# Layer 1 keys as three rounded passes from one parted context buffer, with turned queries copied crosswise

## The diff under test

The keys' weights and the context columns are each kept as a rounded high part and a rounded rest, and the keys are the sum of three products (high x high, high x rest, rest x high). There is one such buffer of columns where there were two in full precision, so the columns of the next batch are written only when all keys of the present one are made. ScalarE writes the high part of both halves and VectorE subtracts it for the rest; before, each engine copied one half. Both goes of transposes now stand behind the keys of step q + 1, and the average is cut into chunks 0 to 3 and 4 to 8 around the second. GpSimd makes the two parts of the weights once. The second product of the queries is gone: ScalarE copies the straight queries to the other 32 partitions with the sign, and the latents' keys move from n = 5 to n = 7 of a tile. Buffers are laid out anew, and the loads of the weights follow another order.

```diff
     def context_columns(b, kk):                                  # ScalarE
-        act.wait_ge(k.p4_cT, 2 * (2 * b + kk) + 2)
-        act.activation(k.ctxT_buf[b % 2][:, kk, BANK:2 * BANK], TP[1], ACT.Copy).then_inc(k.a4_cT, 1)
+        for hf in range(2):
+            act.wait_ge(k.p4_cT, 2 * (2 * b + kk) + hf + 1)
+            if b and kk == 0:
+                act.wait_ge(k.p4_K, 8 * b)
+            act.activation(k.ctxT_hl4[0][:, kk, hf * BANK:(hf + 1) * BANK], TP[hf], ACT.Copy).then_inc(k.a4_cT, 1)
+
+    def turned_queries(t, ps):
+        act.wait_ge(k.v4_q, 2 * t + 2)
+        for h in range(2):
+            for u in range(2):
+                at, to = h * S + (1 - u) * 32, h * S + u * 32
+                m = act.activation(k.q_bd4[to:to + 32, 1, :, :, h * S:(h + 1) * S],
+                                   ps[at:at + 32, :].rearrange("p (m b q) -> p m b q", m=M4, b=BT), ACT.Copy,
+                                   scale=1.0 - 2.0 * u)
+        m.then_inc(k.a4_qkl, 1)
...
     def context_columns(b, kk):                                  # VectorE
-        dve.wait_ge(k.p4_cT, 2 * (2 * b + kk) + 1)
-        dve.tensor_copy(k.ctxT_buf[b % 2][:, kk, 0:BANK], TP[0]).then_inc(k.v4_cT, 1)
+        for hf in range(2):
+            cols = slice(hf * BANK, (hf + 1) * BANK)
+            dve.wait_ge(k.a4_cT, 2 * (2 * b + kk) + hf + 1)
+            dve.tensor_tensor(k.ctxT_hl4[1][:, kk, cols], TP[hf], k.ctxT_hl4[0][:, kk, cols],
+                              ALU.subtract).then_inc(k.v4_cT, 1)
...
-            if m_ == 2 and b + 1 < B:
-                context_columns(b + 1, 0)
...
             weights4(q)
             if q + 1 < 8 * T:
                 keys4(q + 1, 0)
                 keys4(q + 1, 1)
...
             if m_ == 2 and b + 1 < B:
+                context_columns(b + 1, 0)
                 context_columns(b + 1, 1)
...
             if t < T - 1 and n == 7:
-                queries4(t + 1, TP)
+                queries4(t + 1, TP[0])
...
     def keys4(q, half):                                          # TensorE
         for kk in range(KD):
-            m = pe.matmul(KPS[:, cols], k.w_k4[:, kk, m_ * P:(m_ + 1) * P], k.ctxT_buf[b % 2][:, kk, cols],
-                          start=kk == 0, stop=kk == KD - 1)
+            for w, c in PASSES:
+                m = pe.matmul(KPS[:, cols], k.w_k4_hl[w][:, kk, m_ * P:(m_ + 1) * P], k.ctxT_hl4[c][:, kk, cols],
+                              start=kk == 0 and w + c == 0, stop=kk == KD - 1 and w == 1)
...
-            if more:
-                context_columns(b + 1, 0)
...
                 keys4(q + 1, 0)
                 keys4(q + 1, 1)
...
-            if more:
-                pe.wait_ge(k.v4_cT, 2 * b + 3)
-                pe.wait_ge(k.a4_cT, 2 * b + 3)
...
             if more:
-                context_columns(b + 1, 1)
+                context_columns(b + 1, 0)
...
-            if t < T - 1 and n == 5:
-                latent_keys(t + 1, TP[0])
             if t < T - 1 and n == 7:
-                queries4(t + 1, TP)
-            if q >= 2:
+                queries4(t + 1, TP[0])
+                latent_keys(t + 1, TP[1])
+            if more and q >= 2:
+                average4(q // 2 - 1, 0, range(0, KC // 2))
+            if more:
+                pe.wait_ge(k.v4_cT, 4 * b + 6)
+                context_columns(b + 1, 1)
+            if more and q >= 2:
+                average4(q // 2 - 1, 0, range(KC // 2, KC + 1))
+            if not more and q >= 2:
                 average4(q // 2 - 1, n % 2)
```

More of the change, by code:

```diff
@@ L92, in semaphores @@
         signal(n) for n in ("v3_angle", "a3_trig", "p3_mm", "a3_sq", "v3_sum", "a3_root", "v3_x"))
[L94 to L97, removed]
+    k.d_g4, k.g4_made, k.g5_zero, k.v4_var, k.a4_sd, k.v4_rows = (
+        signal(n) for n in ("d_g4", "g4_made", "g5_zero", "v4_var", "a4_sd", "v4_rows"))
+    k.v4_xs, k.p4_xT, k.v4_xT, k.p4_q, k.v4_q, k.p4_kl, k.a4_qkl, k.v4_kbias = (
+        signal(n) for n in ("v4_xs", "p4_xT", "v4_xT", "p4_q", "v4_q", "p4_kl", "a4_qkl", "v4_kbias"))
     k.p4_cT, k.v4_cT, k.a4_cT, k.p4_K, k.v4_kcs, k.p4_S, k.v4_nb, k.a4_exp, k.v4_P, k.p4_T, k.v4_PT, k.a4_PT = (
@@ L142, in storage @@
     k.mask, k.ident16 = sb("mask", [P, S], dt=BF16), sb("ident16", [P, P], dt=BF16)
-    k.stats_c = sb("stats_c", [P, B * KC, 6])
     k.mean_c, k.rstd_c = sb("mean_c", [P, B * KC]), sb("rstd_c", [P, B * KC])
@@ L146, in storage @@
     k.q_bd4 = k.q_bd1[:, :, :, :].rearrange("p (a m) b q -> p a m b q", a=2)
-    k.xs4, k.turn4, k.beta4, k.kbias4 = (sb("xs4", [P, D]), sb("turn4", [P, 2]), sb("beta4", [P, KD]),
-                                         sb("kbias4", [P, M4]))
+    k.xs4, k.beta4, k.kbias4 = sb("xs4", [P, D]), sb("beta4", [P, KD]), sb("kbias4", [P, M4])
     k.w_r6, k.count6 = sb("w_r6", [P, KD, E]), sb("count6", [P, 2 * E])
@@ L204, in storage @@
         k.xs1, k.xT1 = sb("xs1", [P, D], tmp), sb("xT1", [P, KD, P], tmp)
-        k.y1 = sb("y1", [P, D], tmp)
+        k.y1, k.stats_c = sb("y1", [P, D], tmp), sb("stats_c", [P, B * KC, 6], tmp)
         k.qp1 = [halves(f"qp1_{n}", [P, KD, 2 * P], tmp) for n in range(2)]
@@ L213, in storage @@
         k.mx1, k.nb1, k.rs1, k.ri1 = (two(n + "1", [P, 1], tmp) for n in ("mx", "nb", "rs", "ri"))
-    k.w_q4, k.w_k4, k.w_v4 = (sb("w_q4", [P, 2, KD, M4 * P]), sb("w_k4", [P, KD, M4 * P]),
-                              sb("w_v4", [P, KD, M4 * P]))
-    k.rope4, k.w_o4, k.gb4 = sb("rope4", [P, 2, CTX]), sb("w_o4", [P, M4, D]), sb("gb4", [P, 4, D])
+    k.w_q4, k.w_k4 = sb("w_q4", [P, KD, M4 * P]), sb("w_k4", [P, KD, M4 * P])
+    k.w_k4_hl = halves("w_k4", [P, KD, M4 * P], ctx)
+    k.w_v4, k.rope4, k.gb4 = sb("w_v4", [P, KD, M4 * P]), sb("rope4", [P, 2, CTX]), sb("gb4", [P, 4, D])
+    k.w_o4 = sb("w_o4", [P, M4, D])
     k.raw4 = k.xn
[L220 to L224, removed]
+    k.ctx_buf = [sb("ctx_buf0", [P, KC, D])]
+    k.kl4, k.attn4 = sb("kl4", [P, M4, BT, S]), sb("attn4", [P, M4, P])
+    k.ctx_buf.append(sb("ctx_buf1", [P, KC, D]))
+    k.kcs4 = sb("kcs4", [P, 2, CTX])
+    with ExitStack() as tmp:
+        k.xT4, k.lat4 = sb("xT4", [P, KD, P], tmp), two("lat4", [P, BT, D], tmp)
+        k.ctxT_hl4 = halves("ctxT4", [P, KD, CTX], tmp)
+        k.prob4, k.probT4 = sb("prob4", [P, KEYS], tmp), two("probT4", [P, KC + 1, 2 * P], tmp)
+        k.u4 = sb("u4", [P, KD, 2 * P], tmp)
+        few = sb("few4", [P, 2, 3, 2], tmp)
+        k.mx4, k.nb4, k.rs4 = ([few[:, u, n, :] for u in range(2)] for n in range(3))
+    k.select, k.xe = sb("select6", [P, T, E * CAP]), sb("xe6", [P, KD, E * CAP])
+    k.w1_ring = [k.rope4[:, :, :], k.kcs4[:, :, :]] + \
         [k.big[:, 4096 * n:4096 * n + 2048].rearrange("p (k f) -> p k f", k=KD) for n in range(2)]
@@ L227, in storage @@
         [k.big[:, 4096 * n + 2048:4096 * n + 4096].rearrange("p (f d) -> p f d", d=D) for n in range(2)]
[L228 to L235, removed]
 def bank(k, n):
@@ L305, in sync_program @@
         sp.dma_start(k.ctx_raw[b % 2][:, :, :], ctx_rows[b]).then_inc(k.d_ctx[b % 2], 16)
-    sp.dma_start(k.turn4[:, :], g["turn4"]).then_inc(k.d_w4, 16)
     sp.dma_start(k.beta4[:, :], g["beta4"]).then_inc(k.d_w4, 16)
@@ L317, in sync_program @@
     sp.wait_ge(k.p1_S, 8 * (B - 1))
[L318 to L321, removed]
+    sp.dma_start(k.w_k4[:, :, :], rows("L1_xattn_Wkv")[:, :, 0:M4 * P]).then_inc(k.d_g4, 16)
+    sp.dma_start(k.w_q4[:, :, :], rows("L1_xattn_Wq")).then_inc(k.d_w4, 16)
     sp.wait_ge(k.p1_PV, 4 * (B - 1))
@@ L325, in sync_program @@
     sp.dma_start(k.rope4[:, :, :], g["rope4"].rearrange("c p t -> p c t")).then_inc(k.d_w4, 16)
+    sp.dma_start(k.w_v4[:, :, :], rows("L1_xattn_Wkv")[:, :, M4 * P:2 * M4 * P]).then_inc(k.d_w4, 16)
+    sp.wait_ge(k.p1_S, 8 * B)
     sp.dma_start(k.w_o4[:, :, :], rows("L1_xattn_Wo")).then_inc(k.d_w4, 16)
@@ L426, in pool_program @@
         rows(b, 1)
+    pool.wait_ge(k.d_g4, 5 * 16)
+    for kk in range(KD):
+        split(k.w_k4, *k.w_k4_hl, slice(kk, kk + 1), slice(0, M4 * P)).then_inc(k.g4_made, 1)
     pool.wait_ge(k.v1_x, T)
+    pool.wait_ge(k.g4_made, 2)
     for u in range(2):
[L431 to L434, removed]
+        pool.memset(k.lat4[u][S:P, :, :], 0.0).then_inc(k.g4_made, 1)
+        pool.wait_ge(k.g4_made, 2 * u + 3)
+        pool.memset(k.probT4[u][S:P, KC, :], 0.0).then_inc(k.g4_made, 1)
+        pool.wait_ge(k.g4_made, 2 * u + 4)
     masked_keys(T - 1)
@@ L575, in context_columns @@
     def context_columns(b, kk):
-        act.wait_ge(k.p4_cT, 2 * (2 * b + kk) + 2)
-        act.activation(k.ctxT_buf[b % 2][:, kk, BANK:2 * BANK], TP[1], ACT.Copy).then_inc(k.a4_cT, 1)
+        for hf in range(2):
[12 more added lines that the diff above has]
+        m.then_inc(k.a4_qkl, 1)
     def latent_keys(t, ps):
         act.wait_ge(k.p4_kl, t + 1)
-        act.activation(k.kl4[t % 2][:, :, :, :], ps.rearrange("p (m b q) -> p m b q", m=M4, b=BT),
-                       ACT.Copy).then_inc(k.a4_kl, 1)
```

(82 more changed lines are left out.)

## What the kernel has to compute

```python
def _L1_xattn_ref(x, latents, gamma_x, beta_x, gamma_l, beta_l, Wq, Wkv, Wo):
    xn = layer_norm(x, gamma_x, beta_x)          # x: 16 x 1024 x 256
    ln = layer_norm(latents, gamma_l, beta_l)    # latents: 16 x 64 x 256
    q = (ln @ Wq).reshape(b, m, h, d)            # 8 heads of 64
    kv_x = xn @ Wkv
    k_x, v_x = (kv_x[..., :INNER], kv_x[..., INNER:])
    kv_l = ln @ Wkv
    ...
    k_x = rope_rotate_k(k_x)                     # k * cos + neg_half(k) * sin
    ...
    k = jnp.concatenate([k_x, k_l], axis=2)
    v = jnp.concatenate([v_x, v_l], axis=2)
    sim = jnp.einsum('bhid,bhjd->bhij', q, k)
    attn = jax.nn.softmax(sim, axis=-1)
    out = jnp.einsum('bhij,bhjd->bhid', attn, v)
    return out.transpose(0, 2, 1, 3).reshape(b, m, INNER) @ Wo
```

## Baseline

| what | value |
|---|---|
| median of 3 runs | 2492.38 us (2491.98 to 2496.53) |
| the profiled execution | 2490.24 us, span 2488.9 us |
| mean granted TensorE clock | 0.977 of full speed |
| TensorE busy (PE) | 2341.9 us, 94% of the span |
| VectorE busy (DVE) | 1522.3 us, 61% |
| ScalarE busy (ACT) | 780.5 us, 31% |
| chain that ended last | PE 88%, DVE 8%, issue 2%, ACT 1% |

### One profiled run, no edit

The page is one execution under the profiler, slowest core; times in us unless marked ns, Lnnn a source line. Parts: engine busy times, 40 slices in busy tenths (PEclk is TensorE's granted clock), DMA queues, the critical chain, the costliest instruction groups (busy, mean ns, idle before and its releaser), DMA issues.

```text
span 2488.9 us, 34116 instructions
## 1 busy us (share of the span) xinstructions
PE 2341.9 (94%) x13546; PEld 1902.2 (76%) x13546; DVE 1522.3 (61%) x3133; ACT 780.5 (31%) x1366; POOL 354.6 (14%) x308
## 2 busy tenths in 40 slices
PE   6999999999999999999899999999999999997489
PEld 5998989888989989987576667677676766666358
DVE  6877676676767776686665665656565656542321
ACT  2334343434334343443223232222322222222000
POOL 5333332232333322220000000000000000000000
PEclk8999999999999999999999999999999999998599
DMA  6111001011110110121100000000000000001222
GB/s 204 35 35 35 25 28 35 18 35 35 35 35 18 35 35 18 35 86 68 34 18 18 18 18 18 18 17 11 7 18 18 18 18 18 1 1 68 77 67 86
DMA packets 64830, 87.79 MB, mean 35 GB/s; under 512 B 5856, under 2 KB 55712, under 8 KB 64672
## 3 DMA queue, kind: packets, MB, share of 16 engines
q1 hardware_dynamic: 64096, 85.07, 10.5%
q10 hardware_dynamic: 576, 0.54, 0.1%
HBM read 84.55 MB, written 1.05 MB: 34 GB/s over the span
## 4 chain that ended last, share of the span: by engine, by line
PE 88%; DVE 8%; issue 2%; ACT 1%; DMA 0%; SPq 0%; ACTq 0%; DVEq 0%
PE bank L1612 13%; PE bank L1585 13%; PE bank L1893 10%; PE bank L1863 9%; PE bank L1848 8%; PE bank L1595 4%; PE bank L1919 2%; PE bank L1874 2%; PE bank L1558 2%; PE bank L1622 2%; PE bank L1960 1%; PE bank L2176 1%; PE bank L1967 1%; PE bank L1813 1%; PE bank L2156 1%
## 5 line engine op out<-in xcount | busy, mean ns | idle before, releaser
L1612 PE MATMUL bank<-probT_high,ctx_high 128*128 128x256 f32 x1024 | 295.8, 289 | 1.6 <-DVE probT_low L847 1.6
L1612 PE MATMUL bank<-probT_high,ctx_low 128*128 128x256 f32 x1024 | 288.2, 281 | 0.0
L1612 PE MATMUL bank<-probT_low,ctx_high 128*128 128x256 f32 x1024 | 288.1, 281 | 0.0
L484 ACT ACTIVATE probT_high<-bank 128x512 fp32r<-128x512 f32 x256 | 139.2, 596 | 461.4 <-PE bank L1595 461.4
L1893 PE MATMUL bank<-probT,ctx_buf 128*128 128x256 f32 x1024 | 235.2, 383 | 3.4 <-issue 2.9
L1863 PE MATMUL bank<-kcs,q_bd 128*128 128x512 f32 x512 | 232.8, 598 | 2.0 <-DVE kcs L1221 2.0
L1848 PE MATMUL bank<-ctxT_buf,w_k 128*128 128x512 f32 x512 | 230.6, 593 | 0.0
L1893 PEld LDWEIGHTS bank<-probT,ctx_buf 128*128 128x128 f32 x1024 | 193.2, 192 | 36.4 <-issue 9.8
L1585 PE MATMUL bank<-ctxT_high,qp_high 128*128 128x512 f32 x512 | 213.7, 417 | 5.2 <-DVE qp_low L793 5.2
L827 DVE TENSOR_REDUCE mx<-bank 128x1 f32<-128x1024 f32 x128 | 156.4, 1222 | 75.4 <-PE bank L1585 75.0
L1585 PE MATMUL bank<-ctxT_high,qp_low 128*128 128x512 f32 x512 | 201.9, 394 | 0.0
(11 more groups left out here) (300 smaller groups left out, 4125.2 us busy)
## 6 DMA issues: line engine op xcount, KB each, us to landing
ctxT_raw<-in_ctx_T SPq DMA_DIRECT2D x16, 1024.0 KB, 5.0
ctx_raw<-in_ctx SPq DMA_DIRECT2D x16, 1024.0 KB, 5.6
xn<-in_ctx SPq DMA_DIRECT2D x16, 1024.0 KB, 5.3
big<-in_L_ffn_W SPq DMA_DIRECT2D x8, 1024.0 KB, 7.6
ctxT_buf<-in_L_ffn_W SPq DMA_DIRECT2D x4, 1024.0 KB, 5.0
ctx_buf<-in_L_ffn_W SPq DMA_DIRECT2D x4, 1024.0 KB, 8.1
big<-in_L_xattn_Wq SPq DMA_DIRECT2D x1, 1024.0 KB, 5.2
big<-in_L_xattn_WkT SPq DMA_DIRECT2D x1, 1024.0 KB, 12.3
```

Source lines behind the costliest of these rows:

```text
L484: act.activation(k.probT1[0][:, hf * 4:(hf + 1) * 4, pr * P:(pr + 1) * P], TP[hf].rearrange("p (c q) -> p c q", c=4), ACT.Copy).then_inc(k ...
L1612: m = pe.matmul(U[:, kk * 2 * P:(kk + 1) * 2 * P], k.ctx_hl[b][a][:, c, kk * P:(kk + 1) * P], k.probT1[p][:, c, :], start=c == 0 and a + p ...
```

## Forecast, written ahead of the run

From about 1200 us on, in layer 1, TensorE was taken to set the pace. Gains of 33 and 14 us, less 4 and 32, made 11 us gained: 2481 us forecast, 8 times in 10 between 2464 and 2501.

## On the chip

Slower: a run takes 0.98% more time than it did.

| | median | ratio to before, 95% interval |
|---|---|---|
| before | 2493.66 us | |
| after the change | 2518.69 us (2515.95 to 2520.22) | 1.0098 [1.008, 1.0115] |

The change is 25 us slower; 2481 us was forecast. From the page of the kernel after: the span, the engines' busy times, and the chain's shares (PEld is TensorE's loading of the operand that stays in the array, POOL is GpSimd, a name that ends in q is an engine's sequencer).

A forecast was written before the change was run, and what follows sets the result against it.

The forecast's parts named there:

- Rounded keys give 0.67 us a step: Layer 1 keys of one head pair: twelve rounded passes replace 3.44 us in full precision, 0.67 us less for each of 64 steps.
- Queries give 14 us: Layer 1 query projection: its turned half, half of 3.57 us, goes eight times, 14 us gained.
- less 4 where ScalarE's crosswise copies end after the average: Deduction from the queries' gain: an estimated 4 us lost where ScalarE's crosswise copies end after the average.
- 33 + 14 - 4 = 43 us: Steps outside the fifteen context steps: 33 us gained in 49 steps, plus 14 from the queries, less 4 for crosswise copies.
- The context steps lose 32 us: Fifteen steps turning context columns: TensorE idles 4.4 us for VectorE's subtractions; steps end 2.9 or 1.5 us later, 32 us lost.
- The prediction's way to the other side: Fifteen context steps: stall 2 us longer (late ScalarE or slow TensorE start); with copies unhidden too, about 2510 us; slower 0.23.
- Sum: Whole kernel: 33 + 14 - 4 - 32 = 11 us gained; faster given 0.60.

## Looking back

### Why the prediction was wrong

The main cause: in the fifteen steps that bring in the next batch's context columns TensorE idles 4.1 to 4.3 us (2.9 and 3.6 in the first two) for VectorE's subtractions, which stand behind the step's key products, and then works for several microseconds at the lower clock (granted 0.55 over the 5.8 us behind one such wait). In these steps the idling grew by 61.0 - 20.2 = 41 us, of which the shorter keys of the same steps gave back 10: about 31 us for the wait. The clock cost about 30 us more. The 36 us that the shorter keys and queries gave back in all other steps did not cover both. Shown by three runs: with TensorE kept busy by useless matmuls in that wait the changed kernel fell from 2518.69 to 2487.93 us; with the subtractions put ahead of the key products it fell to 2469.48 us, below the 2494.91 us of the kernel before measured with it; and the kernel before, with that one wait added and nothing else of the change, rose to 2568.39 us.

Point by point:

- *Rounded keys give 0.67 us a step.* Right in mechanism and price: three rounded passes took 2.73 to 2.82 us where full precision took 3.44. The steps n = 1, 3 and 4 of a tile became 0.58 to 0.70 us shorter from the second tile on.
- *Queries give 14 us, less 4 where ScalarE's crosswise copies end after the average.* With the keys the sum of all ordinary steps was forecast at 33 + 14 - 4 = 43 us and came to 35.9. The step n = 5, which lost the latents' keys, became 2.38 us shorter as it should. In n = 7, which gained the shorter keys and queries and took over the latents' keys, only 0.15 us of an expected 0.67 was left. TensorE now starts the queries 0.13 us late, since the shorter keys end before ScalarE's copy that it waits for there. It needs 2.02 us for them instead of 1.79; why, no run shows. And it waits 0.16 us for the latents' keys before it transposes the weights, because ScalarE copies them behind the crosswise copies: about 1 us in all, where 4 were put down for these copies. In n = 0 the gain was 0.47 us. The eighth projection lies ahead of the first step, whose scores start only 0.35 us earlier. In the kernel after, the chain of the step n = 7 (L1841 queries, L1855 latents' keys, L1913 average, L1892 first transpose of the weights) reads:

```profile
1709.43 0.13 issue
1709.56 2.02 PE bank L1841 x16
1711.58 1.79 PE bank L1855 x16
1713.37 3.89 PE bank L1913 x18
1717.26 0.27 PE bank L1892
```

- *The context steps lose 32 us, from 4.4 us of idling where 0.84 and 2.16 stood.* As idling it was right: 61.0 us in 15 waits, 4.1 us each on the mean, and with the clock held up by useless matmuls the steps lost 31.0 us. The step of the prediction that failed is the price of the work behind the wait: it took the transposes and the half average at the durations of rows that had been read at the full clock. Behind the longer wait they ran largely at the lower clock and took 1.97 us (once 1.84) and 2.8 to 4.0 us, instead of 1.09 and 2.16 us with the clock held up: 30 us in all. The prediction's way to the other side named a slow start of TensorE after the stall, at 2 us a step; that is what happened, in kind and size, though it stood there beside late copies of ScalarE and without the clock as its reason, and it was left out of the sum.
- *Sum.* 61.2 - 35.9 = 25.3 us longer in the profiles, 25.0 in the medians; 11 us shorter was forecast.

### What to carry to other kernels

When a change turns short waits of TensorE into longer ones, read the granted clock behind every one of the longest waits that the kernel already has (before this change one in seven was followed by slow work), and price the work that follows at either level; the clock's share may be as large as the wait's. A wait is read from the other engine's order of work: here moving two subtractions ahead of four key products on VectorE, with no instruction more or less, was worth 49 us. And matmuls that are thrown away can be a quick test, on the chip, of whether idling or its after-effect costs the time.

### What the runs showed of the hardware

After waits of 2.9 and 3.6 us (the first two) and of 4.1 to 4.3 us (the other thirteen) the granted clock fell to its lower level each time (transposes of 1.84 to 1.97 us in all fifteen steps of the kernel after). In one of these steps, read by stretches, it fell before TensorE had resumed: over the 4.2 us of idling the mean is already 0.81. In the kernel before with the long wait added it fell in five steps only after TensorE had resumed: transposes of 1.06 to 1.07 us, then averages of 5.6 us.

Shorter waits had the same effect only at times. Behind the kernel before's seven waits of 2.16 us the averages ran at the full clock but for one, at 1336 us, where eighteen records took 5.58 us instead of 3.89. With the subtractions ahead of the key products it was two of seven waits of 2.4 us, and none of six of 1.7 us. With the long wait filled by useless matmuls, the two pieces behind it took 3.25 us and the clock stayed at 1.00.

The Trainium skill, in "TensorE: Matmul & The Clock Gate", section "HAM oscillation — how this bites in real kernels", describes a kernel whose matmuls return to half rate after every wait for a load and pay for it in each tile; the trace agrees, with 0.55 behind one of the waits and slow transposes behind all fifteen, and shows that a wait for another engine's copies has the same effect.

Rounded matmuls of 512 columns followed each other every 0.23 us (2.76 us for twelve), full-precision ones every 0.86 us (3.44 us for four, each in two records): three rounded passes cost 0.8 of one full one. "FP8 and Floating Point Precision", section "TensorE Precision Notes", of the Trainium skill, gives four passes for full precision; the ratio of 0.86 to 0.23, 3.7, comes near that.
